# Transposed key weights, centring on VectorE, small products in four column groups, and a new instruction order in an eight-core attention and expert kernel

## The chip, the cores and the metric

The kernel runs on the 8 cores of one Trainium2 chip. Each core has a TensorE (PE; PEld are its weight loads), a VectorE (DVE), a ScalarE (ACT), a GpSimd (POOL) and a SyncE (SP), which issues most of the DMAs. No core talks to another. The metric is the device time of the slowest core in microseconds (us), the median over several runs.

## The reference, cut to what matters

```python
# layer 0 of 4; x is 32 sequences of 32 tokens of 128 features; H = 16 heads of HD = 64
h = ln(x) * ln1_g + ln1_b + (silu(cond) @ W_ada.T + b_ada)[:, None]
q, k, v = split(h @ Wqkv.T)                  # Wqkv: 3072 x 128
q = layernorm(q, per head of 64) * qn_g + qn_b
k = layernorm(k, per head of 64) * kn_g + kn_b
a = softmax(q @ k.T / 8)                     # in each sequence
x = x + (a @ v) @ Wout.T
# then 8 experts (fc1 128 -> 512, tanh-GELU, fc2 512 -> 128), each takes the best CAP = 128
# tokens of all 1024 by the gate softmax(x @ Wgate.T); layers 1 and 2: four modulated
# two-layer blocks; layer 3: graph attention with 16 heads over 20 keys, twice
```

Layernorm of a head subtracts the mean over its 64 outputs. As q and k are linear in h, this subtraction can be made in the weights once: each block of 64 rows of Wqkv less the mean of these rows. The gate needs only `(a @ v) @ Wout.T @ Wgate.T`, so that values, output weights and gate weights can be folded into one small matrix ahead of the attention.

## The kernel before, in words

Each core computes the whole first layer's routing for all 1024 tokens, as 8 groups g = 0 to 7 of 128 tokens (4 sequences), and the rest only for its own 128 tokens, group 0. For each group: `normalize(g)` and `modulate(g)` on DVE with `transpose_h(g)` on PE give `hT`; `queries_keys(g, c)` on PE makes chunk c (512 columns; c = 0, 1 are queries, c = 2, 3 are keys) from `hT` and the centred weights `wqk`; `square(g, c)` on ACT, `square_sum(g, c)` on DVE, `head_log` and `head_power` on ACT and `scale_heads(g, c)` on DVE divide each head by its deviation; `heads_T(g, r)` on PE transposes, `affine` (ACT) and `affine_second` (DVE) copy out; `scores(g)`, `maximum`, `less_max`, `exponent`, `denominator`, `one_over`, POOL's `divide`, `weights_T`, `copy_aT`, `folded_values`, `copy_u4` and `logits(g)` follow.

The centring is made on the chip. `wqk_nat` holds the four chunks untransposed, 256 KB each by a DMA of its own; `centre(c)` makes 4 products of `wqk_nat` with `centring` (the identity less 1/64 in each head), which transpose and centre at once, into a bank of PSUM, and `centred(c)` copies it to `wqk`: c = 0 and 2 on ACT (L511), c = 1 and 3 on DVE (L877). `queries_keys(0, c)` waits for it.

Three kinds of products have few columns: `shift_scale(k)` (L1445, 4 columns; k = 0 early in the first stage, k = 1 to 3 in `late_shift_scale`, after the last expert), `fold_gate(j)` (L1459, 8 columns, 8 products in all) and `fold_values(j)` (L1471, 16 columns, 8 products in all). Each uses the array's full 128 output rows. `copy_gate_blocks` and `copy_folds` on ACT take the folded matrices out; `folded_values(0)` needs them. A product in f32 stands as two records in the trace.

After the eight groups come the experts: `own_tokens`, `own_stats`, `own_aggregate`, `own_normalize` and `own_gT` (DVE) with `own_rstd` (POOL) and `own_transpose` (PE) give `gT`, on which `expert_first(e)` works; `compare(g)` (DVE, bf16 marks of 128x1024) and `count_of(g)` (PE) count the better tokens, `gate_max` to `gate_raised` (DVE) form the gate's probabilities in the four `BATCHES`; `weigh` (DVE) adds the experts. From then on (the stages of `for k in range(4)` and the graph attention) it is a chain of small dependent steps.

All engines run one queue each, in an order that is written out by hand as a list of calls, one list for ACT, DVE and PE each. An instruction waits for semaphores at the head of its queue; what stands behind it waits too. SP issues its DMAs in the order written.

Of the kernel before, what the change touches and what calls it, by code (L numbers as in the profile page):

```python
# [24 lines left out]
ALU = mybir.AluOpType  # L25
# [61 lines left out]
def build(nc, T):  # L87
    with ExitStack() as ctx:
# [69 lines left out]
        ss = sb("ss", [P, 2 * H])  # L158
        vpe = sb("vpe", [P, 2 * H])
# [111 lines left out]
        d_wqk = [sem(f"d_wqk{c}") for c in range(4)]  # L271
        wc_done = [sem(f"wc_done{c}") for c in range(2)]
# [224 lines left out]
        def _(act):  # L497
# [20 lines left out]
            centred(0)  # L518
            act.wait_ge(silu_done, 3)
# [105 lines left out]
            centred(2)  # L625
            head_log(0, 1)
            head_power(0, 1)
            square(0, 2)
            square(0, 3)
# [3 lines left out]
            affine(0, 0)  # L633
            head_log(0, 3)
            head_power(0, 3)
            affine(0, 1)
            affine(0, 2)
            square(1, 1)
            head_log(1, 0)
            head_power(1, 0)  # L640
            affine(0, 3)
            square(1, 2)
            head_log(1, 1)
            head_power(1, 1)
            square(1, 3)
            square(2, 0)
            exponent(0)
            copy_gate_blocks(0)
            head_log(1, 2)
            copy_gate_blocks(1)  # L650
            head_log(1, 3)
            head_power(1, 2)
            head_power(1, 3)
            square(2, 1)
            affine(1, 0)
            head_log(2, 0)
            head_log(2, 1)
            affine(1, 1)
            head_power(2, 0)
            copy_folds()  # L660
            head_power(2, 1)
            affine(1, 2)
            affine(1, 3)
            square(2, 2)
            square(2, 3)
            head_log(2, 2)
            copy_aT(0)
            head_power(2, 2)
            square(3, 0)
            exponent(1)  # L670
            head_log(2, 3)
            copy_values(0)
            head_power(2, 3)
            head_log(3, 0)
            copy_values(1)
            head_power(3, 0)
            square(3, 1)
            affine(2, 0)
            affine(2, 1)
            head_log(3, 1)  # L680
            head_power(3, 1)
            square(3, 2)
            affine(2, 2)
            affine(2, 3)
            square(3, 3)
            square(4, 0)
            copy_aT(1)
            head_log(3, 2)
            head_log(3, 3)
            head_power(3, 2)  # L690
            head_log(4, 0)
            head_power(3, 3)
            square(4, 1)
            head_power(4, 0)
            copy_gates()
# [3 lines left out]
            head_log(4, 1)  # L699
            square(4, 2)  # L700
            head_power(4, 1)
            affine(3, 2)
            affine(3, 3)
            square(4, 3)
            head_log(4, 2)
            square(5, 0)
            head_power(4, 2)
            square(5, 1)
            head_log(4, 3)
            copy_shares(0)  # L710
            copy_aT(2)
            head_power(4, 3)
            head_log(5, 0)
            head_log(5, 1)
# [3 lines left out]
            exponent(3)  # L718
            gate_exp(0)
            square(5, 2)  # L720
            affine(4, 2)
            affine(4, 3)
            head_power(5, 1)
            square(5, 3)
            head_log(5, 2)
            copy_aT(3)
            square(6, 0)
            head_power(5, 2)
            copy_probs(0)
            copy_probs(1)  # L730
            head_log(5, 3)
            head_log(6, 0)
            affine(5, 0)
            head_power(5, 3)
            head_power(6, 0)
            exponent(4)
            affine(5, 1)
            square(6, 1)
            square(6, 2)
            affine(5, 2)  # L740
            affine(5, 3)
            square(6, 3)
            head_log(6, 1)
            head_log(6, 2)
            copy_aT(4)
            head_power(6, 1)
            square(7, 0)
            head_power(6, 2)
            copy_oT(0)
            exponent(5)  # L750
            copy_oT(1)
            head_log(6, 3)
            head_log(7, 0)
            head_power(6, 3)
            affine(6, 0)
            affine(6, 1)
            head_power(7, 0)
            square(7, 1)
            affine(6, 2)
            affine(6, 3)  # L760
            head_log(7, 1)
            head_power(7, 1)
            square(7, 2)
            square(7, 3)
            head_log(7, 2)
            head_power(7, 2)
            copy_aT(5)
            head_log(7, 3)
            head_power(7, 3)
            affine(7, 0)  # L770
            affine(7, 1)
            gate_exp(1)
            affine(7, 2)
            exponent(6)
            gelu_table()
# [8 lines left out]
            hidden(2)  # L784
            copy_aT(7)
            hidden(3)
# [53 lines left out]
        def _(dve):  # L840
# [209 lines left out]
            square_sum(0, 2)  # L1050
            stats(3)
            stats(4)
            square_sum(0, 3)
            scale_heads(0, 2)
            aggregate(3)
            stats(5)
            aggregate(4)
            stats(6)
            aggregate(5)
            stats(7)  # L1060
            aggregate(6)
            scale_heads(0, 3)
# [930 lines left out]
```

## Time and profile before

| | |
|---|---|
| time, 3 runs | median 142.63 us (142.25 to 143.11) |
| the profiled execution | 142.25 us, span of its slowest core 140.5 us, of the other cores 138.5 to 139.8 us |
| granted TensorE clock | 0.995 to 1.000 on all cores, which is the 2.4 GHz level |
| busy in the span | PE 94%, DVE 79%, ACT 78%, POOL 24% |
| HBM | 12.45 MB read, nearly all in the first 63 us |

The profile is of the slowest core. A busy share counts the time from the start to the end of records, and records of one engine overlap by a little, so that instructions follow each other at a somewhat shorter step than their duration. For PE the ends are modelled, and a queue that is always supplied looks busy throughout.

### The profile page before, as it was taken

The page shows a single profiled execution, that of the slowest core. Times are in us where ns is not written, and L with a number is a line of the kernel's source. Part 1 is how long each engine was busy: PE and PEld are TensorE (multiplying, and loading weights), DVE is VectorE, ACT ScalarE, POOL GpSimd, SP SyncE. Part 2 cuts the span into 40 slices and gives each one's busy share as a digit, 9 for nine tenths or more (in the row PEclk, how much of TensorE's full clock was granted, in tenths as well). Part 3 has the DMA queues.
Part 4 walks back from the last instruction along what each step waited for, and adds up shares of the span by engine and source line. Part 5 has one row for each costly group of instructions (what it writes and reads, how often), then busy time and mean ns, then how long its engine had stood idle before and what let it go on. Part 6 is the DMA issues. An engine that isn't in the chain of part 4 may idle for free.

```text
span 140.5 us, 4935 instructions; the slowest of 8 cores (138.5 to 140.5 us)
## 1 busy us (share of the span) xinstructions
PE 132.5 (94%) x1958; PEld 97.5 (69%) x1958; DVE 110.8 (79%) x260; ACT 109.4 (78%) x250; POOL 33.6 (24%) x58
## 2 busy tenths in 40 slices
PE   6799999999999999999999998999999999899981
PEld 5497567866566746677487786899999565668751
DVE  0448999898989998999989989987997455423684
ACT  3227697897999899989989979998994787866270
POOL 8820030110240044084593321100001513000000
PEclk9999999999999999999999999999999999999998
DMA  4999996860800710807100000000000000000000
GB/s 109 212 304 306 363 326 201 304 241 0 297 6 0 237 67 5 297 6 245 63 7 0 5 5 0 5 5 0 5 2 2 5 0 0 0 0 0 5 0 23
DMA packets 4063, 12.84 MB, mean 91 GB/s; under 512 B 708, under 2 KB 1352, under 8 KB 3784
## 3 DMA queue, kind: packets, MB, share of 16 engines
q1 hardware_dynamic: 3896, 12.39, 27.0%
q8 instruction: 16, 0.26, 0.8%
q10 hardware_dynamic: 144, 0.13, 0.4%
q14 instruction: 7, 0.06, 0.1%
HBM read 12.45 MB, written 0.07 MB: 89 GB/s over the span
## 4 chain that ended last, share of the span: by engine, by line
PE 78%; ACT 9%; issue 4%; DVE 4%; DMA 3%; SPq 0%; ACTq 0%; DVEq 0%
PE PS_ALL L1364 17%; PE PS_ALL L1386 8%; PE PS_ALL L1396 6%; PE PS_ALL L1612 5%; PE PS_ALL L1596 5%; PE PS_ALL L1357 4%; PE PS_ALL L1370 4%; DMA fc<-in_wqk 3%; PE PS_ALL L1420 3%; ACT kT L554 3%; PE PS_ALL L1409 2%; ACT sq L526 2%; PE PS_ALL L1848 2%; PE PS_ALL L1437 2%; PE PS_ALL L1838 1%
## 5 line engine op out<-in xcount | busy, mean ns | idle before, releaser
L1364 PE MATMUL PS_ALL<-wqk,hT 128*128 128x512 f32 x64 | 32.6, 611 | 0.0
L526 ACT ACTIVATE sq<-PS_ALL 128x512 f32<-128x512 f32 x32 | 18.8, 594 | 6.2 <-PE PS_ALL L1364 5.6
L882 DVE TENSOR_REDUCE ss<-sq 128x8 f32<-128x512 f32 x32 | 21.2, 677 | 1.8 <-ACT sq L526 1.4
L890 DVE TENSOR_TENSOR qkn<-PS_ALL,rstd 128x512 f32<-128x512 f32 x32 | 21.5, 680 | 0.1
L1386 PEld LDWEIGHTS PS_ALL<-early,qkn 128*128 128x128 f32 x128 | 14.6, 142 | 6.6 <-issue 4.4
L1386 PE MATMUL PS_ALL<-early,qkn 128*128 128x128 f32 x128 | 18.3, 276 | 0.7 <-DVE qkn L890 0.5
L554 ACT ACTIVATE kT<-PS_ALL,early 64x512 f32<-64x512 f32 x24 | 17.9, 769 | 0.1
L363 POOL TENSOR_TENSOR smx<-smx,rden 128x512 f32<-128x512 f32 x6 | 7.1, 1190 | 33.6 <-DVE rden L928 33.6
L1364 PEld LDWEIGHTS PS_ALL<-wqk,hT 128*128 128x128 f32 x64 | 10.2, 192 | 5.3 <-issue 2.9
L546 ACT ACTIVATE qT<-PS_ALL,early 128x512 f32<-128x512 f32 x16 | 12.1, 774 | 1.0 <-PE PS_ALL L1386 1.0
L1357 PE MATMUL PS_ALL<-fc,early 128*128 128x256 f32 (+3 forms) x34 | 10.9, 422 | 0.0
L532 ACT ACTIVATE vpe<-ss,eps 128x8 f32<-128x8 f32 x32 | 8.9, 297 | 0.6 <-DVE ss L882 0.5
L576 ACT ACTIVATE hid<-PS_ALL,early 128x128 f32<-128x128 f32 x32 | 8.8, 391 | 0.0
L1396 PE MATMUL PS_ALL<-kT,qT 128*32 128x64 f32 x512 | 8.8, 221 | 0.1
L1396 PEld LDWEIGHTS PS_ALL<-kT,qT 128*32 128x32 f32 x512 | 7.5, 110 | 1.9 <-ACT kT L554 1.1
L1612 PE MATMUL PS_ALL<-fc,hid 128*128 128x128 f32 x64 | 8.4, 280 | 0.0
L979 DVE TENSOR_TENSOR cmp<-wout_nat,padj 128x1024 bf16<-128x1024 f32 x7 | 8.3, 1210 | 0.0
L1596 PE MATMUL PS_ALL<-gT,fc 128*128 128x128 f32 x64 | 8.2, 278 | 0.0
L478 POOL TENSOR_TENSOR fxg<-x_all,gbias 128x128 f32<-128x128 f32 x4 | 1.8, 452 | 25.2 <-DVE x_all L1247 19.7
L1612 PEld LDWEIGHTS PS_ALL<-fc,hid 128*128 128x128 f32 x64 | 7.6, 192 | 0.0
L1596 PEld LDWEIGHTS PS_ALL<-gT,fc 128*128 128x128 f32 x64 | 7.5, 192 | 0.1
L905 DVE TENSOR_SCALAR kT<-PS_ALL,early 64x512 f32<-64x512 f32 x8 | 6.6, 820 | 0.8 <-PE PS_ALL L1386 0.5
(226 smaller groups left out, 261.9 us busy)
## 6 DMA issues: line engine op xcount, KB each, us to landing
fc<-in_fc SPq DMA_DIRECT2D x8, 512.0 KB, 4.7
mid_sb<-in_mid SPq DMA_DIRECT2D x1, 1666.0 KB, 17.2
rows_sb<-in_rows SPq DMA_DIRECT2D x1, 1286.0 KB, 21.2
fc<-in_wqk SPq DMA_DIRECT2D x4, 256.0 KB, 6.0
mid_sb<-in_ada SPq DMA_DIRECT2D x1, 512.0 KB, 8.3
wout_nat<-in_wout_nat SPq DMA_DIRECT2D x1, 512.0 KB, 9.2
wv_nat<-in_wv_nat SPq DMA_DIRECT2D x1, 512.0 KB, 10.3
wv<-in_wv SPq DMA_DIRECT2D x1, 512.0 KB, 11.6
```

Of the source, the lines that this page charges most:

```text
L526: AC(sq[:, c % 2, :], qk_bank(c), ACT.Square).then_inc(sq_done, 1)
L532: AC(vpe[:, hs], ss[:, hs], ACT.Ln, scale=1.0 / HD, bias=eps0[:, 0:1]).then_inc(vpe_done, 1)
L546: AC(qT[:, rs, :], heads_bank(g, r).rearrange("p (r t) -> p r t", r=4), ACT.Identity, scale=col("qn_g"), bias=col("qn_b")).then_inc(t_copi ...
L554: last = AC(kT[hs, rs, :, par, :], heads_bank(g, r)[hs, :].rearrange("p (r b t) -> p r b t", r=4, t=N), ACT.Identity, scale=col("kn_g")[hs ...
L882: V.tensor_reduce(ss[:, 8 * c:8 * (c + 1)], sq[:, c % 2, :].rearrange("p (h d) -> p h d", d=HD), AX.X, ALU.add).then_inc(ss_done, 1)
L890: V.tensor_tensor(heads(qkn[:, cs]), heads(qk_bank(c)), over(rstd[:, 8 * c:8 * (c + 1)], 8, HD), ALU.mult).then_inc(qkn_done, 1)
L1357: M(out[:, 0:width], ident, fc1[:, 0, 0:width], start=True, stop=True, skip_group_check=True)
L1364: M(qk_bank(c), hT[:, P * g:P * (g + 1)], wqk[:, CH * c:CH * (c + 1)], start=True, stop=True).then_inc(qk_mm, 1)
L1386: last = TR(heads_bank(g, r)[:, P * j:P * (j + 1)], qkn[:, CH * r + P * j:CH * r + P * (j + 1)], ident)
L1396: last = M(S0[bs, :].rearrange("p (u r m) -> p u r m", u=2, m=N)[:, :, r, :], qT[:, r, bs], kT[:, r, b, :, :], start=True, stop=True)
L1596: last = M(bank(e % NQ)[:, P * c:P * (c + 1)], fc1[:, e, P * c:P * (c + 1)], gT[:, :], start=True, stop=True)
L1612: last = M(out_bank(e)[:, 0:D], hid[:, e % NHID, c, :], fc2[:, e, c, :], start=(c == 0 and e < E - 1), stop=(c == DC - 1))
```

## The change

1. The two key chunks (c = 2, 3) arrive transposed and not centred, straight in `wqk`. `centre(2)`, `centre(3)`, `centred(2)` (ACT) and `centred(3)` (DVE) are gone. DVE centres them with two new functions: `head_sums(c)` adds up each head's 64 columns, `less_means(c)` subtracts 1/64 of the sum.
2. `centred(1)` moves from DVE to ACT, where it stands ahead of the two copies to `silu_tok` and `cond_tok`.
3. The products of `shift_scale`, `fold_gate` and `fold_values` are each split into four, of 32 of the 128 output rows.
4. The orders of ACT, DVE and PE are written anew. SP's and POOL's lists stay as they were.

```diff
-                sp.dma_start(wqk_nat[:, c, :, :], T[f"wqk{c}"]).then_inc(d_wqk[c], 16)
+                if c < 2:
+                    sp.dma_start(wqk_nat[:, c, :, :], T[f"wqk{c}"]).then_inc(d_wqk[c], 16)
+                else:
+                    sp.dma_start(wqk[:, CH * c:CH * (c + 1)], T[f"wqk{c}"]).then_inc(d_wqk[c], 16)
...
# ACT
             centred(0)
+            centred(1)
             act.wait_ge(silu_done, 3)
...
# DVE
-            def centred(c):
-
-                dve.wait_ge(wcen_mm, c + 1)
-                V.tensor_copy(wqk[:, CH * c:CH * (c + 1)], bank(T0 + c)).then_inc(wc_done[1], 1)
+            def head_sums(c):
+                dve.wait_ge(d_wqk[c], 16)
+                V.tensor_reduce(wsum[:, 8 * c:8 * (c + 1)], wqk[:, CH * c:CH * (c + 1)].rearrange("p (h d) -> p h d", d=HD), AX.X,
+                                ALU.add).then_inc(wsum_done, 1)
+
+            def less_means(c):
+                heads = wqk[:, CH * c:CH * (c + 1)].rearrange("p (h d) -> p h d", d=HD)
+                dve.wait_ge(wsum_done, c + -1)
+                V.scalar_tensor_tensor(heads, over(wsum[:, 8 * c:8 * (c + 1)], 8, HD), -1.0 / HD, heads, ALU.mult, ALU.add).then_inc(wc_done[1], 1)
...
-            centred(1)
             normalize(1)
 
+            head_sums(2)
+            head_sums(3)
+            less_means(2)
+            less_means(3)
+            square_sum(0, 0)
+            square_sum(0, 1)
+            modulate(1)
+            scale_heads(0, 0)
+            square_sum(0, 2)
+            square_sum(0, 3)
+            scale_heads(0, 1)
+            scale_heads(0, 2)
             normalize(2)
-            square_sum(0, 0)
-            modulate(1)
-            square_sum(0, 1)
-            scale_heads(0, 0)
-            centred(3)
-            scale_heads(0, 1)
...
# DVE, the end of the groups
-            compare(1)
             affine_second(6, 2)
...
             gate_raise(1)
-            gate_raised(1)
+            compare(1)
             compare(0)
...
# PE
-                    pe.wait_ge(wc_done[c % 2], c // 2 + 1)
+                    pe.wait_ge(wc_done[c >= 2], c + 1 if c < 2 else c + -1)
...
-                    last = M(ADA[:, GB * (2 * k + j):GB * (2 * k + j + 1)], mid(f"{name}{k}"), siluT[:, 0:GB], start=True, stop=True)
+                    for q in range(4):
+                        qs = slice(32 * q, 32 * (q + 1))
+                        last = M(ADA[qs, GB * (2 * k + j):GB * (2 * k + j + 1)], mid(f"{name}{k}")[:, qs], siluT[:, 0:GB], start=True, stop=True)
...
-                    last = M(own_bank(1, 1)[:, E * r:E * (r + 1)], wout_nat[:, P * r:P * (r + 1)], wgate, start=True, stop=True)
+                    for q in range(4):
+                        last = M(own_bank(1, 1)[32 * q:32 * (q + 1), E * r:E * (r + 1)], wout_nat[:, P * r + 32 * q:P * r + 32 * (q + 1)], wgate,
+                                 start=True, stop=True)
...
-                    last = M(wu[:, r % 4, :, r // 4, :], wv_nat[:, r, :], wg_blk[:, r, :, :], start=True, stop=True)
+                    for q in range(4):
+                        qs = slice(32 * q, 32 * (q + 1))
+                        last = M(wu[qs, r % 4, :, r // 4, :], wv_nat[:, r, qs], wg_blk[:, r, :, :], start=True, stop=True)
...
             transpose_h(1)
-            centre(2)
-            centre(3)
             queries_keys(0, 2)
             queries_keys(0, 3)
             queries_keys(1, 0)
+            shifts_and_scales()
             heads_T(0, 0)
-            shifts_and_scales()
...
```

On PE the three early kinds of small products now stand as three blocks: `shifts_and_scales` ahead of `heads_T(0, 0)`, `fold_gate(0)` to `(2)` after `heads_T(0, 3)` with `fold_gate(3)` ahead of `scores(0)`, and `fold_values(0)` to `(3)` after `queries_keys(2, 0)`. `queries_keys(2, 2)`, `transpose_h(3)` and `queries_keys(2, 3)` now stand ahead of `heads_T(1, 3)`. On DVE seven of the eight `stats` and `aggregate` pairs move later among the products of group 0 and 1, and `denominator(6)` stands ahead of `own_gT`.

## Rows read from the trace of the kernel before

**Rows 1.** The page: busy time by engine, and the span in 40 slices.
```profile
PE 132.5 (94%) x1958; PEld 97.5 (69%) x1958; DVE 110.8 (79%) x260; ACT 109.4 (78%) x250; POOL 33.6 (24%) x58
PE   6799999999999999999999998999999999899981
DVE  0448999898989998999989989987997455423684
```

**Rows 2.** Four stretches (start:end, length, each engine's busy us, PEclk, DMA, GB/s).
```profile
9.65:21.00 11.35, 11.23 (x56) 7.03 (x56) 10.09 (x26) 8.15 (x21) 2.30 (x4) 1.00 1.00 329
21.00:42.00 21.00, 20.76 (x293) 13.99 (x291) 19.50 (x37) 18.37 (x47) 3.32 (x5) 1.00 0.50 177
42.00:84.00 42.00, 41.75 (x869) 28.89 (x868) 39.65 (x79) 38.88 (x93) 16.28 (x23) 1.00 0.23 78
84.00:107.90 23.90, 23.26 (x428) 21.87 (x428) 22.02 (x60) 21.75 (x49) 1.05 (x1) 1.00 0.01 3
```

**Rows 3.** The chain that ended last: start us, us, what.
```profile
12.19 1.79 PE PS_ALL L1370 x16
...
23.40 0.54 PE PS_ALL L1459 x4
...
30.55 0.39 PE PS_ALL L1409 x32
30.94 1.06 PE PS_ALL L1364 x2
...
34.62 0.86 PE PS_ALL L1364 x2
...
39.22 0.28 PE PS_ALL L1437 x31
...
98.80 1.08 PE PS_ALL L1572 x40
...
107.22 1.24 PE PS_ALL L1445 x12
```

**Rows 4.** DVE's waits by releaser in these four stretches (us, times, longest).
```profile
DVE wqk L877 <- PE PS_ALL L1370: 0.6, 1, 0.6
DVE ss L882 <- ACT sq L526: 0.5, 2, 0.3
...
DVE kT L905 <- PE PS_ALL L1386: 0.5, 1, 0.5
DVE ss L882 <- ACT sq L526: 0.4, 1, 0.4
DVE mx L912 <- PE PS_ALL L1396: 0.3, 1, 0.3
...
DVE mx L912 <- PE PS_ALL L1396: 0.6, 2, 0.4
DVE gmax L934 <- PE PS_ALL L1437: 0.4, 1, 0.4
DVE hT L871 <- PE PS_ALL L1352: 0.2, 1, 0.2
...
DVE gmax L934 <- PE PS_ALL L1437: 1.1, 3, 0.5
```

**Rows 5.** DVE and POOL in the first 15 us, in order of time.
```profile
9.35 0.30 DVE L850 BATCH_NORM_AGGREGATE mv<-st 128x2 f32<-128x6 f32 x2
10.01 0.73 POOL L357 TENSOR_TENSOR rstd<-vpe,neghalf 128x2 f32<-128x2 f32 x1
10.21 0.69 DVE L877 COPY wqk<-PS_ALL 128x512 f32<-128x512 f32 x1 [0.56 <-PE PS_ALL L1370]
10.81 0.59 DVE L864 TENSOR_SCALAR xn<-x_all,mv,rstd 128x128 f32<-128x128 f32 x2
11.69 0.69 DVE L882 TENSOR_REDUCE ss<-sq 128x8 f32<-128x512 f32 x1 [0.29 <-ACT sq L526]
```

**Rows 6.** DVE instructions by form: count, busy us, mean ns, idle before.
```profile
L979 DVE TENSOR_TENSOR cmp<-wout_nat,padj 128x1024 bf16<-128x1024 f32 x7 | 8.3, 1210 | 0.0
L871 DVE SCALAR_TENSOR_TENSOR hT<-PS_ALL,early,shiftb 128x128 f32<-128x128 f32 x8 | 2.8, 346 | 0.4 <-PE PS_ALL L1352 0.2
L1300 DVE SCALAR_TENSOR_TENSOR kblk<-PS_ALL,early,mid_sb 128x320 f32<-128x320 f32 x2 | 1.0, 547 | 1.8 <-PE PS_ALL L1880 1.8
L1008 DVE TENSOR_TENSOR smx<-smx,rden 128x512 f32<-128x512 f32 x1 | 0.7, 691 | 0.0
```

**Rows 7.** The end of the last expert: PE and DVE in order of time.
```profile
107.05 1.40 PE L1445 MATMUL PS_ALL<-siluT,mid_sb 128*128 128x4 f32 x12
108.31 0.89 PE L1802 MATMUL PS_ALL<-mid_sb,silu_tok 128*128 128x384 f32 x2
109.14 0.71 PE L1791 MATMUL PS_ALL<-tokens_of,share 4*128 4x128 f32 x4
109.77 0.33 PE L1834 MATMUL PS_ALL<-early,fxn 128*128 128x128 f32 x1
108.98 0.35 DVE L1259 TENSOR_SCALAR fxn<-x_all,fmv,frstd 128x128 f32<-128x128 f32 x1 [0.60 <-ACT frstd L801]
```

More of the change, by code:

```diff
@@ L624, in _ @@
             head_power(0, 0)
-            centred(2)
+            square(0, 2)
+            square(0, 3)
             head_log(0, 1)
             head_power(0, 1)
-            square(0, 2)
-            square(0, 3)
             head_log(0, 2)
@@ L1072, in _ @@
             maximum(0)
+            square_sum(1, 3)
+            scale_heads(1, 1)
+            square_sum(2, 0)
+            normalize(3)
             less_max(0)
-            scale_heads(1, 1)
-            square_sum(1, 3)
-            square_sum(2, 0)
+            scale_heads(1, 2)
+            copy_u4(0)
+            square_sum(2, 1)
+            scale_heads(1, 3)
             denominator(0)
+            modulate(3)
             one_over(0)
-            square_sum(2, 1)
-            scale_heads(1, 2)
@@ L1081, in _ @@
-            scale_heads(1, 3)
-            own_turn()
-            affine_second(1, 2)
-            copy_u4(0)
             scale_heads(2, 0)
-            modulate(3)
             scale_heads(2, 1)
             square_sum(2, 2)
+            affine_second(1, 2)
+            square_sum(2, 3)
+            scale_heads(2, 2)
+            square_sum(3, 0)
+            normalize(4)
+            square_sum(3, 1)
             maximum(1)
+            normalize(5)
             less_max(1)
-            normalize(5)
@@ L1092, in _ @@
-            square_sum(2, 3)
-            square_sum(3, 0)
-            denominator(1)
-            one_over(1)
-            scale_heads(2, 2)
+            square_sum(3, 2)
             scale_heads(2, 3)
-            square_sum(3, 1)
+            scale_heads(3, 0)
             dve.wait_ge(lg_mm, 1)
             modulate(4)
-            scale_heads(3, 0)
+            denominator(1)
+            scale_heads(3, 1)
+            one_over(1)
+            own_turn()
             affine_second(2, 2)
-            normalize(6)
@@ L1117, in _ @@
             denominator(2)
+            dve.wait_ge(lg_mm, 2)
+            modulate(5)
+            one_over(2)
+            affine_second(3, 2)
+            normalize(6)
+            square_sum(4, 2)
+            square_sum(4, 3)
             scale_heads(4, 1)
-            one_over(2)
-            square_sum(4, 2)
-            affine_second(3, 2)
-            square_sum(4, 3)
             square_sum(5, 0)
+            maximum(3)
             copy_u4(2)
-            square_sum(5, 1)
-            maximum(3)
@@ L1127, in _ @@
             scale_heads(4, 2)
+            scale_heads(4, 3)
             less_max(3)
             gate_max(0)
-            scale_heads(4, 3)
+            square_sum(5, 1)
             gate_less(0)
@@ L1135, in _ @@
             one_over(3)
+            gate_den(0)
             affine_second(4, 2)
[L1137 removed]
             square_sum(5, 2)
+            scale_heads(5, 1)
             gate_over(0)
+            square_sum(5, 3)
+            gate_prob(0)
+            normalize(7)
+            maximum(4)
             copy_u4(3)
[L1141 to L1146 removed]
             less_max(4)
@@ L1182, in _ @@
-            gate_less(1)
-            less_max(6)
+            scale_heads(7, 3)
             own_normalize()
+            denominator(6)
+            own_gT()
             gate_den(1)
-            scale_heads(7, 3)
+            one_over(6)
             gate_over(1)
-            own_gT()
-            denominator(6)
+            copy_u4(6)
             gate_prob(1)
-            one_over(6)
+            affine_second(7, 2)
             gate_raise(1)
-            affine_second(7, 2)
-            copy_u4(6)
```

330 lines of the change are left out of this document (161 added, 169 removed).

## The prediction

> **What bounds the kernel now.** I read the busy line and the 40 slices first [rows 1]: PE 94%, but DVE stands at 8 and 9 tenths through the same slices, so taking work from PE alone need not help. Then four stretches [rows 2]. Up to 107.9 us PE is busy in 97.0 of 98.25 us, DVE in 91.3, ACT in 87.2. PE is the bound, and DVE is next, only 7 us behind it; ACT has 11 us. The chain of waits [rows 3] runs through PE nearly without a break from 29 us to 109 us. Last I read what DVE waits for [rows 4]: 0.6 + 0.5 us up to 21 us; 1.2 us up to 42; 1.7 us up to 84 (the three rows and another 0.5 us for `sq`); and after that 1.1 us for `gmax`, of which 0.4 us is the wait counted already. That is 4.7 us of true waits in 98 us; the rest of DVE's idle time, some 2.3 us, is the small gap between an instruction and the one that depends on it, which stays. After 108 us a chain of small steps sets the time, and only one of the edits lies there.
>
> **PE's share of the change.** `centre(2)` and `centre(3)` are 16 records, 1.79 us on the chain [rows 3]; they go. The small products of the first stage are 4 + 16 + 16 = 36 records. One costs 1.24 / 12 = 0.103 us in a run of its kind [rows 3], so 3.7 us. They become 144 records of 32 output rows. The nearest rows are products of just this form: `logits` with 8 columns, 0.28 us for 31, and `folded_values` with 32 columns, 0.39 us for 32 [rows 3], so 0.009 to 0.012 us each; 144 by 0.012 is 1.7 us. A return from such a block to full products has a price of its own: `queries_keys` takes 1.06 us behind one and 0.86 us elsewhere [rows 3]. Three blocks more come to 0.6 us at most, and I take 0.5. So the products go from 3.7 to 2.2 us, and PE is relieved of 1.79 + 1.5 = 3.3 us ahead of 30 us. From above the price of a split product is bounded by the counts, which also stream next to nothing: 1.08 us for 40 records, 0.027 us each [rows 3]. With that the 144 take 3.9 us and nothing is saved on them. I take the low value, as its rows have the form, the type and the rotation over four output groups.
>
> The Trainium skill speaks against this edit: "TensorEngine Tiling (Array Packing)", Instruction Overhead, gives each matmul some 60 cycles and says that a factor should not be taken from a dimension that is small already. By that page, an estimate, 144 records at 2.4 GHz would take 3.6 us and the split would gain nothing; the rows of `logits` in this trace, 0.009 us for a record of 8 columns, disagree with it where the four groups take turns. The same page says that a change of tiling mode drains the array, and the 0.2 us behind each block agrees.
>
> **DVE's share.** It loses `centred(1)` and `centred(3)`: each takes its queue 0.60 us (10.21 to 10.81) [rows 5]. It gets two `head_sums`, reductions of 128x512 as `square_sum` is (0.69 us, a step of 0.6) [rows 5], and two `less_means`, whose form is not in the trace. From below I bound it by the 128x512 product from SBUF, 0.691 us; from above by the two rows of the same instruction, 0.346 us at 128 and 0.547 us at 320 columns, which give 0.75 us at 512 [rows 6]. At steps of 0.6 to 0.66 us the four are 2.5 us, so DVE has net 1.3 us more.
>
> They also stand badly. `normalize(1)` is ahead of them and waits for POOL's `rstd`, which ends at 10.74 us [rows 5]. DVE, free at 9.65 us, so stands still for 1.16 us, where it waited 0.56 us before. Then come `normalize(1)` (to 11.1), the sums (to 12.3) and `less_means` (to 13.6). Their weights were issued by 3.1 us and there are 8 us for them to land. Queued behind is `square_sum(0, 0)`, which goes from 11.69 to about 13.5 us, and with it `scale_heads(0, 0)` from 13.35 to 15.0. PE waits for both: it has no centring to do, `queries_keys(0, 2)` starts at 13.1 instead of 13.97 us and `queries_keys(0, 3)` ends at 14.7 instead of 15.9, but `queries_keys(1, 0)`, which needs `scale_heads(0, 0)`, starts at about 15.8, just as before. Thus all that PE saves on the centring becomes idle time there. Walking on in the new order, `affine_second(0, 2)` starts at 20.5 us against 19.96, with some 0.7 us of statistics still open: DVE is 1.2 us late at 21 us. From there PE has less to do than before and DVE sets the pace.
>
> **ACT's share.** It loses one copy of 0.58 us, and `centred(1)` goes there in place of `centred(2)`. The two small copies now stand behind it, which moves `square(0, 0)` from 11.06 to 11.2 us; DVE is not ready for it before 13.5, so this costs nothing; were DVE free it would cost 0.15 us.
>
> **The new order.** `compare(1)` (1.21 us [rows 6]) leaves the stretch ahead of `own_gT`, `denominator(6)` (0.6 us) enters it. If PE were the bound, the experts would start that much earlier and the gain were 0.6 to 0.8 us. But DVE has the work to do later, where it is busy in 22.0 of 23.9 us [rows 2] and where the last `compare` already stands next to the last count. In a sum by DVE this edit counts nothing. It also keeps the sum short: up to the last `weigh`, DVE's time is its work, its small gaps, the start and the waits that remain.
>
> **The tail.** The 12 late records of `shift_scale` become 48, so 1.24 us becomes about 0.55. Behind them stand L1802 and L1791, then `TR` of `fxn` at 109.77 us, while `fxn` is ready at 109.33 us [rows 7]. PE is 0.4 us late there; of 0.7 us saved, 0.37 us shows.
>
> **The sum.** Change of DVE's time up to 108 us = +1.3 (work) + 1.16 (start) + w − 4.7 (all waits before, the first 0.56 among them) = w − 2.2 us, where w is what DVE still waits between 11 and 108 us. It was 4.1 us before, with PE as the bound; its floor is 0. PE, ahead by 3.3 us less what it stood still, removes most of what was a wait for PE (2.7 us), and the squares of ACT wait for PE in turn. I let a third of 4.1 remain, 1.35 us. That gives −0.85 us, and −0.37 us in the tail: −1.2 us. Against the profiled execution's own 142.25 us (span 140.5) it is 141.05 us; this execution is the fastest of the three runs, 0.38 us under the median, and on the median of 142.63 us I say 141.4 us.
>
> **Rivals.** About 0.7 us (0.5%) is what a measurement of this kernel can tell from no change.
> - *DVE runs almost dry of waits* (w from 0 to 0.5): −2.1 to −2.6 us, 140.0 to 140.5 us. For it: the order is written from end to end. Against: ACT too is at 93% from 42 to 84 us [rows 2]. Chance 0.13.
> - *The gain is eaten* (w from 1.9 to 3.3): within 0.7 us either way, about 142.6 us. The 1.2 us of lateness at 21 us is passed round the three engines, each of which is over 90% busy. Chance 0.16.
> - *The split does not pay*: 0.027 us for each small record [rows 3]. PE is relieved of 1.8 us only and of nothing in the tail, and loses 0.3 to 0.5 us to the extra blocks; with w near 2.0 the change is −0.2 us, 142.4 us. That is also what the skill's page would lead to. Chance 0.08.
> - *DVE's new work in front decides* (the other side): the four instructions ahead of `square_sum(0, 0)` push the first group's square, log, power and scale behind them, the new order doesn't take the waits away, and w stays at 4.1. Then +1.9 − 0.37 = +1.5 us, 144.2 us. It is slower by over 0.5% from w = 3.3 us on. For it: all 1.2 us of lateness at 21 us is seen in the walk; against it: waits for PE must then be as long with 3.3 us less of PE's work. Chance 0.20.
>
> My forecast (w from 0.5 to 1.9, −0.7 to −2.1 us, 140.5 to 141.9 us) has 0.43. Faster by over 0.5%: 0.43 + 0.13 = 0.56; within: 0.24; slower: 0.20. The range goes from the floor, 140.0, up to 143.6, past the first part of the slower case, and leaves out about 2 in 10 with what may fall below.
>
> **What the profile after would show.** L1370 with 16 records in place of 32, the first-stage products at 0.012 us a record, `less_means` at 0.69 to 0.75 us, `square_sum(0, 0)` at 13.5 us, a wait of PE for `qkn` near 15 us, PE under 97 us and DVE near 92.5 us of busy time up to the end of the experts, and `TR` of `fxn` right behind `fxn`. The forecast is wrong if DVE's waits add up to over 2 us, if `scale_heads(0, 0)` holds PE much beyond 15.8 us, or if a late transfer holds `head_sums`.

## The result, and the profile after it

The changed kernel takes 148.68 us (median of three runs, 148.22 to 149.42) against 142.44 us for the kernel before on the same chip (141.98 to 143.11): ratio 1.044, 95% interval 1.037 to 1.052. The prediction said 141.4 us, at most 143.6. Runs in which one half of the chip was disturbed are left out here and below.

The page of the profiled execution (148.68 us, span 146.9), the rows that answer to [rows 1], with the granted clock:
```profile
span 146.9 us, 5194 instructions; the slowest of 8 cores (142.7 to 146.9 us)
PE 132.5 (90%) x2086; PEld 93.4 (64%) x2086; DVE 111.7 (76%) x262; ACT 109.8 (75%) x250; POOL 32.8 (22%) x58
PE   7876899099999999999999999899999999899981
DVE  0649799705999999999899988999998645343583
PEclk9996999956999999999999999999999999999999
```
PE is busy exactly as long as before, and the span is 6.4 us longer. The eighth slice (25.7 to 29.4 us) is empty on PE, the ninth on DVE, which runs out of work a slice later, and in the ninth and tenth TensorE's clock was granted at 0.5 to 0.6 (its lower level is 0.50, 1.2 GHz). The stretches of [rows 2], now of the changed kernel's slowest core:
```profile
9.65:21.00 11.35, 8.84 (x45) 4.54 (x44) 10.02 (x21) 6.68 (x18) 0.33 (x1) 0.85 1.02 325
21.00:42.00 21.00, 16.64 (x294) 9.93 (x294) 14.10 (x32) 13.86 (x36) 2.42 (x3) 0.84 0.37 126
42.00:84.00 42.00, 41.69 (x815) 27.89 (x804) 39.99 (x80) 39.43 (x94) 16.91 (x25) 1.00 0.30 103
```
From 42 us on PE is as busy as before, 41.7 of 42 us. The loss lies ahead of that: PE is busy 2.4 us less than before in the first stretch and 4.1 us less in the second, and DVE and ACT of this core sit idle with it. The chain that ended last (start us, us, what) answers to [rows 3] and names the place:
```profile
12.21 3.55 PE PS_ALL L1377 x4
...
21.51 0.58 PE PS_ALL L1475 x43
...
25.53 4.04 issue
29.57 1.04 PE PS_ALL L1490 x60
```
"issue" is time in which the engine waited for nothing that the profile shows. It stands in the middle of a run of 64 equal products with no semaphore between them. The first row is another loss of this core: x4 took 3.55 us, where the same four take 1.98 at the full clock (core 2). The granted clock of core 1 was 0.50 there, behind waits of 0.64 us for `xn` and 1.46 us for `wqk`:
```profile
12.00:15.40 3.40, 3.19 (x4) 1.51 (x5) 3.25 (x7) 1.10 (x3) 0.00 (x0) 0.50 1.00 336
```
Cores 2 to 7 of this execution had waits of 1.2 to 1.5 us for `wqk` too and kept the full clock there (core 0 had a fall of its own, from 7.5 to 11.0 us). Why core 1 did not is open. Now the pause. In core 0 (start, us, line, form, count, idle time ahead and its releaser):
```profile
24.33 0.24 PE L1490 MATMUL PS_ALL<-wg_blk,wv_nat 128*32 128x16 f32 x4
28.20 1.04 PE L1490 MATMUL PS_ALL<-wg_blk,wv_nat 128*32 128x16 f32 x60 [3.63 <-issue]
```
All eight cores stop there, behind the fourth record of `fold_values`, for 2.9 to 4.3 us. That is the 211th record of PE in every core.

What PE lacks is its own program. The list of DMA queues holds one named "instruction", q8: 17 packets and 0.28 MB on this page, 16.5 KB each, 16 packets before. In core 0 the first of its packets behind 20 us stands at 25.5 to 26.0 us:
```profile
q1 hardware_dynamic: 38, 0.19, 109.1%
q8 instruction: 1, 0.02, 16.1%
```
PE goes on 2.5 us behind its start (25.67), at 28.20; over the eight cores it is 2.3 to 2.9 us. In the kernel before, the corresponding packet is at 24.5 to 25.0 us, hardly earlier, but PE needs it only at 28.9 us, so nothing is seen of it:
```profile
q1 hardware_dynamic: 69, 0.14, 85.3%
q8 instruction: 1, 0.02, 12.1%
```
The 16 KB pieces fit a count in the built programs. A record of PE is two instructions, a weight load and a product; with the instructions that only wait, the fourth record of `fold_values` ends at PE's instruction 444. If a piece is 256 instructions of 64 bytes, two pieces end at 512; the 68 left over would be the launch's own, ahead of the kernel (my estimate, from this one difference). The kernel before reaches instruction 444 at its record 208, 11 records into `folded_values`. The Trainium skill, "Runtime: NRT & Kernel Launch", Instruction fetch mechanics, has engines fetch their instructions over a DMA queue of their own in 16 KiB blocks of 256, and calls the cost of crossing a boundary "mostly hidden". The size agrees with the 16.5 KB packets here; hidden it is in the kernel before, and not in this one, which pays 2.9 to 4.3 us.

The start of the changed kernel's DVE went nearly as the prediction walked it. Core 0, which answers to [rows 5]:
```profile
10.17 0.35 DVE L869 TENSOR_SCALAR xn<-x_all,mv,rstd 128x128 f32<-128x128 f32 x1 [1.14 <-POOL rstd L362]
10.43 1.27 DVE L881 TENSOR_REDUCE wsum<-wqk 128x8 f32<-128x512 f32 x2
11.62 1.28 DVE L887 SCALAR_TENSOR_TENSOR wqk<-wsum,wqk 128x512 f32<-128x512 f32 x2
12.82 1.27 DVE L892 TENSOR_REDUCE ss<-sq 128x8 f32<-128x512 f32 x2
```

### The profile page after: what moved, and what is told of

The parts are those of the page before. It is cut to its first block, busy times and chain, and to the rows that moved or that the text cites. A ratio compares the mean times of both kernels' runs of the same rounds, so it can differ in the third digit from the quotient of the medians.

```text
span 146.9 us, 5194 instructions; the slowest of 8 cores (142.7 to 146.9 us)
## 1 busy us (share of the span) xinstructions
PE 132.5 (90%) x2086; PEld 93.4 (64%) x2086; DVE 111.7 (76%) x262; ACT 109.8 (75%) x250; POOL 32.8 (22%) x58
## 4 chain that ended last, share of the span: by engine, by line
PE 66%; DVE 13%; issue 9%; ACT 5%; DMA 4%; SPq 1%; POOL 1%; ACTq 0%; DVEq 0%
PE PS_ALL L1377 19%; PE PS_ALL L1399 10%; PE PS_ALL L1409 5%; DMA x_all<-in_x_second 4%; PE PS_ALL L1370 4%; PE PS_ALL L1433 3%; DVE cmp L989 2%; PE PS_ALL L1422 2%; PE PS_ALL L1615 2%; PE PS_ALL L1865 2%; ACT kT L560 2%; PE PS_ALL L1631 1%; PE PS_ALL L1450 1%; PE PS_ALL L1855 1%; PE PS_ALL L1513 1%
## 5 line engine op out<-in xcount | busy, mean ns | idle before, releaser
L1377 PE MATMUL PS_ALL<-wqk,hT 128*128 128x512 f32 x64 | 35.3, 655 | 2.0 <-DVE wqk L887 1.5
L892 DVE TENSOR_REDUCE ss<-sq 128x8 f32<-128x512 f32 x32 | 21.3, 678 | 1.1 <-ACT sq L532 0.8
L1399 PE MATMUL PS_ALL<-early,qkn 128*128 128x128 f32 x128 | 20.4, 292 | 0.2 <-issue 0.2
L1399 PEld LDWEIGHTS PS_ALL<-early,qkn 128*128 128x128 f32 x128 | 15.3, 148 | 7.1 <-issue 5.3
L1377 PEld LDWEIGHTS PS_ALL<-wqk,hT 128*128 128x128 f32 x64 | 11.1, 208 | 8.1 <-issue 4.2
L368 POOL TENSOR_TENSOR smx<-smx,rden 128x512 f32<-128x512 f32 x6 | 6.3, 1048 | 28.5 <-DVE rden L938 28.5
```

The lines of the kernel that those rows point to most:

```text
L892: V.tensor_reduce(ss[:, 8 * c:8 * (c + 1)], sq[:, c % 2, :].rearrange("p (h d) -> p h d", d=HD), AX.X, ALU.add).then_inc(ss_done, 1)
L1377: M(qk_bank(c), hT[:, P * g:P * (g + 1)], wqk[:, CH * c:CH * (c + 1)], start=True, stop=True).then_inc(qk_mm, 1)
L1399: last = TR(heads_bank(g, r)[:, P * j:P * (j + 1)], qkn[:, CH * r + P * j:CH * r + P * (j + 1)], ident)
```

## The experiments

**First four: which part of the change costs it.**

*The values whole.* The changed kernel with one of three splits undone:
```diff
-                    for q in range(4):
-                        qs = slice(32 * q, 32 * (q + 1))
-                        last = M(wu[qs, r % 4, :, r // 4, :], wv_nat[:, r, qs], wg_blk[:, r, :, :], ...)
+                    last = M(wu[:, r % 4, :, r // 4, :], wv_nat[:, r, :], wg_blk[:, r, :, :], ...)
```


> The changed kernel with fold_values in 16 records again (48 fewer in the first stage). Code theory: PE ran dry after its 211th product record in every core, because the next 16 KB of its code came late behind the data; the position is a number of instructions, not a place in the kernel. The stall then moves to a later place with about the same number of records, near heads_T or queries_keys of group 1 or 2 at 29 to 30 us, and shrinks from 3 to 4 us to under 1.5 us; time 143.5 to 146 us. Rival (the DVE work in front and the new order cost the time, the pause is a wait at fold_values): the pause stays in fold_values, time 148 to 149.5 us.

Measured: 149.84 us, ratio 1.056 (1.046 to 1.065). The pause is still behind record 211, 2.5 to 4.4 us. I had not seen that only records ahead of the place can move it, and `fold_values` begins four records ahead of it. So it could not tell a record from an instruction, and taken alone it agrees with the rival, which had the pause stay in `fold_values` and 148 to 149.5 us. The runs below decide.

*Nothing split*: the same for all three places.
```diff
-                    for q in range(4):
-                        last = M(own_bank(1, 1)[32 * q:32 * (q + 1), E * r:E * (r + 1)], wout_nat[:, P * r + 32 * q:...], ...)
+                    last = M(own_bank(1, 1)[:, E * r:E * (r + 1)], wout_nat[:, P * r:P * (r + 1)], wgate, ...)
...
+                    last = M(ADA[:, GB * (2 * k + j):GB * (2 * k + j + 1)], mid(f"{name}{k}"), siluT[:, 0:GB], ...)
```


> The changed kernel with none of the three products split: weights, DVE centring and new order alone. Code theory: no pause of PE over 0.5 us ahead of 35 us, no granted clock under 0.9 behind it, time 141 to 144 us. Rival (DVE's work in front or the new order decide): 147 us or more even with PE's pause gone.

Measured: 145.04 us, ratio 1.025 (1.018 to 1.032), between the two expectations. No pause, and a clock of 1.00 in all cores up to 111 us (core 6 alone was at 0.50 for 3.4 us behind that). So the pause is not all of the loss: DVE stands 1.8 to 1.9 us later than before in the four layers (core 0, statistics of the first layer done at 108.2 against 106.5 us, of the fourth at 123.1 against 121.2).

*The split alone*: these three edits the other way round, on the kernel before.


> The kernel before with the three products split and nothing else. Code theory: the 108 added records bring the 211th record forward from 30.6 us to about 26 us, PE pauses there 2 to 4 us with no semaphore to wait for, and the time is 145 to 148 us although PE has less to do. Rival (split products are cheap or cost by themselves, without a pause): 141 to 143 us.

Measured: 147.32 us, ratio 1.038 (1.031 to 1.045). The split makes 5.2 us by itself; the whole change made 6.2. The pause is 2.3 to 6.0 us long. In the order of the kernel before, the 211th record is in `fold_gate`, and there the pause stands (core 3):
```profile
28.05 0.39 PE L1462 MATMUL PS_ALL<-early,wout_nat 128*32 128x8 f32 x12 [3.36 <-issue]
```
A different place in the code, line and product, the same number. So it isn't `fold_values`, its operands or its banks.

*The transfers held.* The changed kernel, SP waiting ahead of the middle weights and all behind them:
```diff
+            sp.wait_ge(wu_mm, 1)
             sp.dma_start(mid_sb[:, NADA:NMID], T["mid"]).then_inc(d_mid, 16)
```


> The changed kernel, with SP holding mid, the small constants, adj, wout and rows until fold_values is done; nothing of PE's program changes. Code theory: the DMA engines are nearly free when PE's code is asked for near 22 us, so that the pause after the 211th record shrinks from 3 to 4 us to under 1 us, and the time to 140 to 144 us. If the pause were the time of the fetch itself, or a wait of fold_values, it would stay at 3 us or more and the time at 147 to 150 us.

Measured: 144.5 us (two runs, 143.95 and 145.02), ratio 1.019 (1.009 to 1.029). A little over the 140 to 144 expected. The pause behind record 211 is gone in all eight cores. From 20 to 26 us core 0's 16 DMA engines carried, in the changed kernel and then here:
```profile
q1 hardware_dynamic: 636, 1.60, 76.6%
q8 instruction: 1, 0.02, 1.3%
```
```profile
q1 hardware_dynamic: 2, 0.03, 3.6%
q8 instruction: 2, 0.03, 2.3%
```
The piece of code that came at 25.7 us is at 21.3, and the next at 25.0. PE of core 0 passes record 84, where the first 256 instructions end by the same count, at 20.4 to 20.8 us in the kernel before, the changed one and this one. So I read: on entering a piece PE asks for the next one. With idle DMA engines it stands on its queue 0.7 to 0.9 us behind that record, behind data 4.4 to 5.4 us in the changed kernel (all cores). And PE of core 0 needs 3.8 us from there to the next boundary in the changed kernel, but 8.5 us before. But six cores now pause 1.1 to 2.2 us near 40 us, behind record 455, amid the transfers that SP issued from 24.4 to 28.6 us. Core 4:
```profile
39.69 0.69 PE L1400 MATMUL PS_ALL<-early,qkn 128*128 128x128 f32 x2 [1.44 <-issue]
```

**Second four: a smaller hold, and the keys alone.** The hold of this group stands ahead of the last three transfers only (`adj`, `wout`, `rows`):
```diff
+            sp.wait_ge(wu_mm, 1)
             sp.dma_start(adj[:, :], T["adj"]).then_inc(d_adj, 16)
```

*Split alone with that hold, on the kernel before.*


> The kernel before with the three products split, and SP holding adj, wout and rows until fold_values is done. Code theory: with the split alone PE ran dry after its 211th record for 3 to 5 us; with the DMA engines free by then the pause is gone, and what PE saves on the small products shows: 140 to 142 us, at or under the kernel before. Rival (the split costs in itself, whatever the transfers do): 145 us or more.

Measured: 145.51 us, ratio 1.029 (1.023 to 1.035), from a single run. The time is what the rival named, but the pause that the hold was to remove is still there, 1.25 to 4.1 us, shorter in some cores only. So the run does not say what a split without a pause costs.

*The changed kernel with that hold.*


> The changed kernel, holding only adj, wout and rows (2 MB) until fold_values is done; mid flows as before. Code theory: no pause at the 211th record, and unlike the wider hold none at the next piece near 38 us either, so that all cores come near the best core of that run: spans 139 to 140.5 us, time 141 to 144 us. If held traffic must collide with some piece, spans of 142 us and a second pause of over 1 us stay.

Measured: 145.99 us, ratio 1.025 (1.022 to 1.027). The expected end of the pause did not come: it is 0.75 to 2.7 us, with the middle weights still flowing ahead of it. The time follows it, 2.7 us less.

*The same, and `head_sums(2)` ahead of `normalize(1)`*, so that DVE works while it waits for `rstd`.
```diff
             token_stats(range(*STATS[1]))
+            head_sums(2)
             normalize(1)
-            head_sums(2)
             head_sums(3)
```


> As the run with adj, wout and rows held, with head_sums(2) ahead of normalize(1), so that DVE adds while it waited 1.1 us for POOL. Theory of the DVE start: DVE sets the pace of the first 30 us, so 0.4 to 0.7 us less than with the hold alone. Rival (PE or ACT set it, or the wait reappears later): within 0.3 us of it.

Measured: 145.59 us, ratio 1.023 (1.020 to 1.025). PE's wait for `wqk` went from 1.46 to 0.86 us, the time by 0.4 us; the intervals overlap, and it is not clear whether that is the gain of 0.4 to 0.7 or the rival's 0.3.

*The keys alone*: their transposed weights, sums and means on VectorE, in the order of the kernel before, nothing split.
```diff
-            centred(1)
+            head_sums(2)
             normalize(1)
+            head_sums(3)
+            less_means(2)
+            less_means(3)
...
             scale_heads(0, 0)
-            centred(3)
...
-            centre(2)
-            centre(3)
```


> The kernel before with the keys' part alone (transposed weights, head_sums(2) ahead of normalize(1), the other three DVE instructions behind it, centred(1) on ACT), in the old order, nothing split. If DVE's four instructions ahead of square_sum(0, 0) set the pace: 143 to 145 us, with PE idle over 1 us between 12 and 16 us. If PE's relief of 1.8 us shows: 140 to 141.8 us. No pause at the 211th record in either case, as the number of records falls.

Measured: 143.3 us, ratio 1.006 (1.003 to 1.010), as expected if DVE sets the pace. PE is relieved of 1.79 us, and stands still for 1.92 us in the same place (core 0):
```profile
11.58 1.98 PE L1376 MATMUL PS_ALL<-wqk,hT 128*128 128x512 f32 x4 [0.91 <-DVE wqk L887]
14.57 1.10 PE L1376 MATMUL PS_ALL<-wqk,hT 128*128 128x512 f32 x2 [1.01 <-DVE qkn L900]
```
Every milestone of DVE behind it, `less_max(0)` to the fourth layer, is 1.0 to 1.1 us late, the same from 24 to 122 us: it is never made up.

**Third four: code against products, and what a split is worth.**

*Waits only*, on the kernel before:
```diff
                 pe.wait_ge(hT_done, 2)
+                for _ in range(160):
+                    pe.wait_ge(const_done, 4)
                 shift_scale(0)
```


> The kernel before with 160 waits, all long fulfilled, put on TensorE ahead of the early shift and scale products; two of them make one instruction, so 80 instructions and not one product more. The built programs show that the pauses of the changed kernel, of the split alone and of the values whole all stand behind TensorE's instruction 443 or 444 (211 records, two instructions each, and 21 or 22 of waits alone). Theory (the code comes in pieces of 256 instructions, late): a pause without a semaphore of 1 to 3.5 us behind records 169 to 171, in fold_values, reached about 25.4 us; whatever the 80 instructions themselves take shows as idle time ahead of L1447; time 144 to 147 us. Rival (the many small products themselves stall the engine): no pause, only the time of the waits, at most 143.5 us. Rival (the 211th record or the place matters, not the instruction): a pause behind record 211.

Measured: 152.33 us, ratio 1.070 (1.065 to 1.074), and no pause behind record 170. The test failed through its own price. In a built program two such waits make one instruction, and the 80 took 6.57 us:
```profile
23.88 0.98 PE L1445 MATMUL PS_ALL<-siluT,mid_sb 128*128 128x4 f32 x4 [6.57 <-issue]
```
That is 82 ns each, and PE's clock stood at 0.51 to 0.68 from 20 to 30 us. PE came to the boundary after 33 us (36.8 in core 0), when the code, on its queue at 28.2 in core 0, was long there. A later boundary gives what this one did not, below.

*The late products alone split*, on the kernel before (`shift_scale(k)` for k of 1 to 3).
```diff
+                    if k == 0:
+                        last = M(ADA[:, GB * (2 * k + j):GB * (2 * k + j + 1)], mid(f"{name}{k}"), siluT[:, 0:GB], ...)
+                        continue
+                    for q in range(4):
+                        qs = slice(32 * q, 32 * (q + 1))
+                        last = M(ADA[qs, GB * (2 * k + j):GB * (2 * k + j + 1)], mid(f"{name}{k}")[:, qs], siluT[:, 0:GB], ...)
```


> The kernel before with only the late shift and scale products split (twelve records become forty-eight near 106 us, nothing else). Nothing changes ahead of the 208th record, so no pause; the transposed fxn stands ready earlier by 0.3 to 0.4 us and the four layers move by as much: 142.1 us, 0.3 under the kernel before, ratio 0.997 to 0.999. If the split does not pay there either, 142.4; if the code runs out again near 106 us, over 143.

Measured: 142.22 us against 142.70, ratio 0.997 (0.9945 to 0.9998). This is the one version that beats both kernels, by 0.4 to 0.5 us. Its row answers to the first of [rows 7]:
```profile
105.65 0.58 PE L1450 MATMUL PS_ALL<-siluT,mid_sb 128*32 128x4 f32 x48
```
From first to second layer DVE takes 4.8 us instead of 5.2, in all cores.

*All three split, the transfers held in two steps*, on the kernel before.
```diff
+            sp.wait_ge(wu_mm, 1)
             sp.dma_start(mid_sb[:, NADA:NMID], T["mid"]).then_inc(d_mid, 16)
...
+            sp.wait_ge(s_done, 3)
             sp.dma_start(adj[:, :], T["adj"]).then_inc(d_adj, 16)
```


> The kernel before with all three places split and SP's transfers held in two steps: the middle weights and what follows until the folded values are done, the adjacency, the output weights and the rows until the third scores. Theory (the code is late because it stands behind the data): the pause behind record 211 goes or shrinks below 1 us in nearly all cores, TensorE keeps 2.4 GHz, and the split shows its gain: 141 to 142.8 us. If holding only moves the contention to the third piece, near 957 instructions and 36 us, a pause of 1 to 2 us stands there and the time is 143 to 145. If the split is dear by itself, about 147 as without the hold.

Measured: 149.97 us, ratio 1.050 (1.044 to 1.056), worse than without a hold, and the most useful run. The pause at record 211 is at most 0.66 us, with the clock at 1.00 from 11 to 60 us. But the transfers pushed back met the experts' weights. From 58 to 64 us in core 5 the queues held
```profile
q1 hardware_dynamic: 501, 1.83, 95.6%
q14 instruction: 1, 0.01, 1.1%
q8 instruction: 1, 0.02, 0.9%
```
and PE ran dry behind record 946 in all eight cores, for 2.1 to 4.4 us, with the clock at 0.50 behind it in seven:
```profile
65.03 0.43 PE L1439 MATMUL PS_ALL<-u,aT 128*32 128x8 f32 x17 [2.83 <-issue]
```
In the stretch in front, free of pauses, the split can be seen as it was meant. Core 5 from 21 to 30 and from 30 to 42 us, in the kernel before and then here:
```profile
21.00:30.00 9.00, 8.83 (x123) 6.71 (x111) 8.42 (x16) 7.69 (x24) 1.05 (x1) 1.00 0.73 250
30.00:42.00 12.00, 12.00 (x178) 7.15 (x178) 10.93 (x21) 10.70 (x25) 2.27 (x4) 1.00 0.39 111
```
```profile
21.00:30.00 9.00, 7.93 (x230) 5.07 (x230) 8.80 (x16) 8.02 (x25) 1.05 (x1) 1.00 0.25 63
30.00:42.00 12.00, 12.00 (x176) 6.98 (x176) 11.02 (x22) 10.70 (x24) 2.27 (x4) 1.00 0.32 103
```
PE has 0.9 us less to do and waits 0.85 us for `qkn`, where it had waited 0.17:
```profile
27.72 1.25 PE L1388 MATMUL PS_ALL<-early,qkn 128*128 128x128 f32 x8 [0.85 <-DVE qkn L892]
```
`less_max(1)`, `(2)` and `(3)` end at 33.9, 45.6 and 55.5 us, and at 33.7, 45.3 and 55.2 us before. In this core the split is worth nothing ahead of the tail, even where it costs nothing.

*`fold_values` alone split*, on the kernel before: the first diff of this section the other way round.


> The kernel before with only fold_values split, 48 records more. Instruction 443 is then reached at record 209, the last of fold_values, near 27.4 us instead of 28.8. Theory (piece of code that starts on its queue at 24.5 to 26.0 us and can be used about 2.3 us later): pause of 0 to 1 us in a part of the cores; time 142 to 143.5 us. If split products cost in proportion to their number (48 of the 108 records and 5.2 us), 144.7.

Measured: ratio 1.017 (1.009 to 1.024), from 144.24 and 145.54 us. The time is over the theory's 142 to 143.5 and agrees with the rival's 144.7; it cannot tell them apart. The places can. Four cores pause behind record 209 for 0.6 to 1.8 us, as said, and the others at the boundaries further on, which I had not reckoned with.

Here are all idle stretches of PE of over 0.55 us that end in "issue" behind 9 us, in all eight cores of the kernels so far, the waits of "waits only" left aside. The traces hold as many records of PE as the built programs hold products, so a record's number gives its instruction exactly.
```
boundary        reached by   records, kernels (number of cores)
444 + 256 k     the record
444             443, 444     211: changed (8), values whole (8), split alone (8), small hold (8, 8, 8), two steps (1); 209: values split (4)
700             700          336: split alone (1); 334: values split (2)
956             956          455: transfers held (6), sums first (1); 456: split alone with small hold (3)
1468            1467         697: values whole (1); 699: changed (1), transfers held (1), small hold (4)
1724            1723         821: two steps (2)
1980            1980         946: two steps (8)
3004            3003         1436: values split (3); 1396: waits only (3)
```
Where the record ends one instruction short, the last of the piece is the weight load of the next product. No such stretch lies anywhere else. These are seven boundaries, 256 instructions or a multiple of it apart, in several orders of instructions and on many lines. The last row tells instruction from record: the 80 instructions that only wait bring that boundary forward by 40 records, from 1436 to 1396, and the pause (0.59 us) goes with it, while its instruction number stays. At 1468 the pause of "values whole" stands on another line and record than that of the changed kernel, with the same number.

**The last pair: where the new order costs.** Keys part, no split, the orders of all three engines exchanged at a cut near 24 us. With the new order behind, on TensorE:
```diff
             heads_T(0, 0)
             shifts_and_scales()
...
             fold_gate(3)
-            heads_T(1, 0)
-            queries_keys(2, 1)
             fold_values(0)
             fold_values(1)
-            heads_T(1, 1)
             fold_values(2)
             fold_values(3)
+            heads_T(1, 0)
+            queries_keys(2, 1)
```
With the new order in front, the lines ahead of the cut change and those behind it stay.

> The keys part of the change without any split; up to some 24 us (TensorE's fold_gate(3), VectorE's square_sum(1, 1), ScalarE's head_power(1, 0)) in the order of the kernel before, from there on in the new order. The keys alone in the old order took 143.58 us and in the new order 145.04. If the price of the new order arises behind 24 us (own_gT and the end of the experts put late): 145.0, ratio 1.018 or more, gT at 86.0 us or later in core 0. If it arises in the first 24 us: 143.6, ratio near 1.007.

> The counterpart of the run beside it: new order up to some 24 us, the order of the kernel before from there on; keys part, no split. If the price of the new order arises in front: 145.0 us, ratio 1.018 or more. If it arises behind: 143.6 us, ratio near 1.007, gT at 85.6 us. If both halves cost a part, both runs lie near 144.3.

Measured: 148.32 us with the new order behind (ratio 1.038, 1.032 to 1.044) and 145.67 in front (1.019, 1.014 to 1.023). The ratio named for each half is reached by both: the front half costs about what the whole new order does (1.025), the half behind more. So the seam behind 24 us has a price of its own, and the pair doesn't place the order's. The pair shows something else. With the new order behind, PE has two short waits at the seam, 0.93 us for `kT` and 0.57 us, in every core. In core 0 and five others the clock fell behind them, in cores 1 and 6 it did not (24 to 30 and 30 to 36 us, core 0, then core 1):
```profile
24.00:30.00 6.00, 5.43 (x32) 4.89 (x32) 4.04 (x7) 1.86 (x8) 0.00 (x0) 0.77 0.80 290
30.00:36.00 6.00, 6.00 (x51) 3.63 (x50) 2.48 (x6) 4.24 (x11) 0.00 (x0) 0.66 0.15 55
```
```profile
24.00:30.00 6.00, 5.43 (x60) 4.41 (x48) 3.68 (x7) 2.55 (x11) 0.00 (x0) 1.00 0.87 282
30.00:36.00 6.00, 5.98 (x55) 3.08 (x53) 5.46 (x11) 5.93 (x15) 1.05 (x1) 1.00 0.14 59
```
`own_gT` ends at 91.4 us in core 0 and at 88.7 us in core 1: the same waits cost 2.7 us more where the clock falls.

## Why the prediction was wrong

**The step that failed is the one that prices PE's share**: 144 records at 0.012 us, "PE is relieved of 1.79 + 1.5 = 3.3 us ahead of 30 us". The price of a record was about right: 16 take 0.31 us, 48 take 0.58. What it left out is that a record is also two instructions of program, which PE gets by DMA. The 108 records added ahead of 30 us bring instruction 444 forward from 28.9 to 24.6 us in core 0, while the code behind it can be used only at 28.2 us (26.8 to 29.6 over the cores), behind weights that flow at 269 GB/s from 20 to 26 us. The split alone cost 5.2 us (ratio 1.038). Of core 0's 5.3 us at the fourth layer, the kernel with nothing split has 1.9. The pause of 3.63 us is about the other 3.5; the clock of 0.50 from 28.0 to 31.4 us and the tail's gain of 0.4 are left to cancel, which no run took apart.

**The same step failed a second time, in what a relieved PE is worth.** The sum took DVE's waits, w, down from 4.1 to 1.35 us because PE would run ahead. Neither half of the relief brought that about. The 1.79 us of centring turned into 1.92 us of waiting for `wqk` and `qkn`, as the walk had said in so many words for that place; I then still let the waits shrink later. Of the 0.9 us of the splits 0.7 turned into a longer wait for `qkn` (0.85 us instead of 0.17). With nothing split, DVE of core 0 waits at least as long as before up to the first layer. The kernel before, then that with nothing split:
```profile
9.65:106.50 96.85, 95.56 (x1640) 71.14 (x1638) 90.66 (x199) 86.54 (x206) 22.33 (x33) 1.00 0.34 111
9.65:108.20 98.55, 94.66 (x1621) 69.29 (x1620) 92.45 (x201) 85.73 (x205) 21.32 (x32) 1.00 0.32 109
```
DVE is idle 6.2 us, then 6.1. Its waits by releaser, without the one for `rstd`, come to 4.1 us, then 4.6: w did not fall. That is the rival "DVE's new work in front decides", which had 0.20. Without its tail gain it said +1.9 us; core 0 was 1.8 us late at the first layer, and the time of the slowest core was 2.9 us longer. That 1.9 comes so near 1.8 is in part luck: DVE's busy time grew by 1.8 us, where the sum had 1.3, and its small gaps, which the sum let stay, shrank from 1.5 to 0.4 us.

**The order counts nothing**: not so. Keys with the new order took 145.04 (ratio 1.025), with the old 143.3 us (1.006), on two chips; the median spans of their cores are 141.3 and 140.3 us. So the order as a whole has cost 1 to 2.6 us, by the spans, the times or the ratios. Some 0.4 us of that can be the place of `head_sums(2)`, which stands ahead of `normalize(1)` in the cheaper kernel only. Where the rest arises is open.

**What held.** DVE's wait for `rstd` was 1.14 us (said 1.16). `less_means` took 0.68 us, just under its bounds of 0.69 and 0.75. `square_sum(0, 0)` started 2.65 us behind `normalize(1)` (said 2.7, from 10.81 to 13.5). PE's wait for `qkn` near 15 us came. But `queries_keys(1, 0)` behind it started at 15.1 us in core 0, against 14.0 before, and not "just as before". The tail gained 0.4 us between layers, 5.2 to 4.8, and 0.3% of the time (said 0.37 us). A split product costs what its form said, not what the rival "the split does not pay" took.

**The other rivals.** DVE was not run dry, and no gain was there to be eaten. None of them had code arriving late: the dearest said 144.2 us, 4.5 us under the measured time.

The Trainium skill spoke against the split by its "TensorEngine Tiling (Array Packing)", Instruction Overhead, with 60 cycles to a matmul. The trace disagrees on that: 48 records in 0.58 us are 0.012 us each. What made the split dear was the same multiplication of instructions, by another way.

## What to carry to other kernels

Count the instructions that an edit adds ahead of a stretch of heavy transfers, not only their time: at 256 instructions a piece and some 5 us of queueing behind 270 GB/s, a stream of products of 0.012 us outruns its own program (128 of them take 1.5 us). A pause with no releaser that keeps its number of instructions while lines and order change is the sign; put such splits where the queues are quiet, as the late products here. And before work is taken from the busiest engine, walk to the next value it needs from the second busiest: if that is already due, the relief becomes a wait.

## What the runs showed of the hardware that I had not expected

PE's program comes over queue q8 in packets of 16.5 KB, and has to share the DMA engines with the data: 0.7 to 0.9 us after PE passed record 84 with the engines idle, 4.4 to 5.4 us with them 77% busy (core 0), and 5.4 to 8.9 us in the kernel with the split alone, which passes that record at 17 to 19 us. In the changed kernel PE starts 2.3 to 2.9 us behind the start of such a packet. Had the kernel before the same delay (an estimate), core 0 would have at least 28.9 − (24.9 + 2.9) = 1.1 us to spare at instruction 444.

TensorE's granted clock fell behind the pauses of 2.9 to 4.3 us in all eight cores of the changed kernel, to 1.2 GHz (0.50), in core 1 from 29.0 to 35.8 us. It did not fall behind a pause of 3.0 us in core 0 of the split alone with the small hold. In one run it fell behind waits of 0.93 and 0.57 us, in six cores of eight. The same waits with and without the fall differed by 2.7 us.

A PE instruction that only waits, on a semaphore long there, took 82 ns (80 in 6.57 us), as long as nearly seven split products.
